# Band attention: whole stacks per transfer, short memsets, both selects on GpSimd, two copies on ScalarE

**Profiler page.** How to read it: one execution, slowest core, us unless ns; L and a number is a source line. 1 busy time by engine, 2 the same in 40 slices (tenths; PEclk the granted TensorE clock), 3 DMA queues, 4 the chain that set the end, 5 groups by cost and what they waited for, 6 DMA issues and landing times. The chain is left out here.

```text
span 2792.3 us, 44683 instructions
## 1 busy us (share of the span) xinstructions
PE 2259.8 (81%) x12108; PEld 1443.1 (52%) x12108; DVE 2020.6 (72%) x5078; ACT 1293.4 (46%) x2291; POOL 895.7 (32%) x631
## 2 busy tenths in 40 slices
PE   7968788779999866977994878888876788888877
PEld 3322222357777524655671656565632566565633
DVE  4658888678888756766765878787834878787844
ACT  4244453446666522433342635454544535354544
POOL 0069999310000232211220615253300516152500
PEclk9879999879999986998997999999998889999989
DMA  1023222122120123011001000000000000000000
GB/s 55 2 92 109 102 90 90 61 63 61 31 61 31 44 86 106 25 36 44 22 10 64 1 1 0 0 0 0 0 23 8 1 1 0 0 0 0 0 1 30
DMA packets 39481, 94.54 MB, mean 34 GB/s; under 512 B 5560, under 2 KB 14032, under 8 KB 38416
## 3 DMA queue, kind: packets, MB, share of 16 engines
q1 hardware_dynamic: 39312, 92.59, 10.3%
HBM read 80.64 MB, written 10.88 MB: 33 GB/s over the span
## 5 line engine op out<-in xcount | busy, mean ns | idle before, releaser
L572 DVE TENSOR_TENSOR_SCAN ms_st<-ms_ring,ms_inp 128x1024 f32<-128x1024 f32 x128 | 289.5, 2284 | 47.8 <-POOL ms_inp L539 35.9
L607 PE MATMUL ms_p_y<-ms_st,k_consts 128*128 128x512 f32 x512 | 258.9, 633 | 76.6 <-DVE ms_st L572 76.4
L539 POOL TENSOR_TENSOR ms_inp<-ms_w,ms_Bb 128x1024 f32<-128x1024 f32 x128 | 296.5, 2377 | 7.4 <-DVE ms_st L572 7.4
L1671 ACT ACTIVATE at_ss<-at_ms,at_nmx 128x128 f32<-128x128 f32 x512 | 169.1, 391 | 223.1 <-DVE at_nmx L1779 223.1
L1847 POOL TENSOR_TENSOR at_oT<-at_oT 128x512 f32<-128x512 f32 x128 | 164.7, 1286 | 335.5 <-DVE at_oT L1717 335.4
L1311 ACT ACTIVATE ba_pT<-ba_p_t 128x512 f32<-128x512 f32 x240 | 131.7, 595 | 234.5 <-PE ba_p_t L1195 234.5
L835 ACT ACTIVATE mo_hid<-mo_p_up,b_gw 128x512 f32<-128x512 f32 x256 | 169.3, 691 | 131.6 <-PE mo_p_up L82 130.8
L1833 POOL TENSOR_TENSOR at_lns<-at_q,d_dc 128x512 f32<-128x512 f32 x128 | 136.5, 1069 | 261.2 <-PE at_bank L1562 258.6
L82 PE MATMUL at_bank<-at_sh_hi,d_qk_w_hi 128*128 128x512 f32 x256 | 143.2, 559 | 94.4 <-DVE at_sh_lo L75 83.8
L1329 DVE CUSTOM_DVE_ANT_0 ba_dump<-ba_p_s,c_cm,ba_gmin 128x256 f32<-128x256 f32 x384 | 163.4, 480 | 77.1 <-PE ba_p_s L1178 74.4
L607 PEld LDWEIGHTS ms_p_y<-ms_st,k_consts 128*128 128x128 f32 x512 | 91.2, 195 | 243.7 <-DVE ms_st L572 170.8
(11 more groups left out here) (243 smaller groups left out, 5390.3 us busy)
## 6 DMA issues: line engine op xcount, KB each, us to landing
ms_Bb<-B_scratch SPq DMA_DIRECT2D x16, 2048.0 KB
mo_wb<-w_scratch SPq DMA_DIRECT2D x8, 2048.0 KB
c_kst<-qk_scratch SPq DMA_DIRECT2D x48, 128.0 KB
c_qx<-qk_scratch SPq DMA_DIRECT2D x192, 32.0 KB
bw_w_full<-in_W SPq DMA_DIRECT2D x2, 2048.0 KB
qk_scratch<-rq_hi SPq DMA_DIRECT2D x16, 256.0 KB
qk_scratch<-rq_lo SPq DMA_DIRECT2D x16, 256.0 KB
c_qx<-ba_mT SPq DMA_DIRECT2D x256, 2.0 KB
```

Source lines behind the costliest of these rows:

```text
L539: nc.gpsimd.tensor_tensor(inp[:, at % NI, :], w[:, c, :], Bb[:, q % 2, i, :], ALU.mult).then_inc(inp_done, 1)
L572: nc.vector.tensor_tensor_scan(st[:, at % NT, :], ring[place(b, k) % ND][:, :], inp[:, at % NI, :], 0.0, ALU.mult, ALU.add).then_inc(st_do ...
L607: last = nc.tensor.matmul(p_y[:, c, a, :], ident, st[:, at % NT, a * TILE:(a + 1) * TILE], start=False, stop=n == NS - 1)
L1671: nc.scalar.activation(pr[:, s, :], ms[:, s % 4, :], ACT.Exp, bias=nmx[:, s:s + 1], scale=-1.0).then_inc(exp_done, 1)
```

**Old kernel.**

| | before |
|---|---|
| time, median of 3 runs | 2805.67 us (2803.05 to 2807.09) |
| profiled execution: its own time | 2794.42 us |
| its span in the profile | 2792.3 us |
| PE, PEld busy | 2259.8, 1443.1 us |
| DVE, ACT, POOL busy | 2020.6, 1293.4, 895.7 us |
| ba_p_s matmul (L1178) first and last start | 1079.4, 1445.8 us |

**Task.**

```python
def _L1_attn_ref(x, qkv_w, out_w):
    EMB = 128
    HEADS = 16
    HEAD_DIM = EMB // HEADS
    BLOCK = 32
    N_GLOBAL = 4
    WINDOW = 128
    ...
    q, k, v = (qkv[0], qkv[1], qkv[2])
    q = q * cos + rotate_half(q) * sin
    k = k * cos + rotate_half(k) * sin
    ...
    blk = i // BLOCK == j // BLOCK
    glob = (i < N_GLOBAL) | (j < N_GLOBAL)
    slide = jnp.abs(i - j) <= WINDOW
    mask = (blk | glob | slide) & (j <= i)
    scores = jnp.einsum('bhqd,bhkd->bhqk', q, k) * scale
    scores = jnp.where(mask[None, None], scores, jnp.finfo(scores.dtype).min)
    attn = jax.nn.softmax(scores, axis=-1)
    out = jnp.einsum('bhqk,bhkd->bhqd', attn, v)
    out = jnp.transpose(out, (0, 2, 1, 3)).reshape(B, S, E)
    return out @ out_w.T
```

**Patch.** A transfer now fills all 26 rows of a group of a stack: the scratch is laid out in the order of the stacks (`[2, 16, 26, T]`), each upper part that a stack wants twice is stored twice (six stores a tile, not four), and the two constant rows of each head are written to the scratch once from an input. The loads of a chunk of queries are 4 issues, not 16, those of a sequence of keys 4, not 12. The maximum's parts are ordered so that 4 issues a tile carry them, not 8, and SyncE issues them ahead of the loads. The memsets are cut into pieces of 1024 columns, some of which move into `rope_qkv`. For tiles with a global part the a = 0 half is masked by a select too, in place of the mask matmul. ScalarE, not VectorE, copies the turned global probabilities and the negated global scores. Semaphore counts follow; some of them are left out below.

```diff
+ROWS = 2 + 3 * DH
 MASKED = -1e30
 MASKED_R = -float(2 ** 100)
 
 
-def load_queries(sp, parts, zeros, qx, n, q_in):
+def load_queries(sp, parts, qx, n, q_in):
 
     for G in range(4):
-        for r, z in enumerate((0, 1, 0)):
-            sp.dma_start(qx[32 * G + 2 + 8 * r:32 * G + 10 + 8 * r, n % RING_Q, 4 * G:4 * G + 4, :],
-                         parts[z, 32 * G:32 * G + 32, n * CHUNK:(n + 1) * CHUNK].rearrange("(e d) n -> d e n", d=DH)
-                         ).then_inc(q_in[n % RING_Q], 16)
-        sp.dma_start(qx[32 * G:32 * G + 2, n % RING_Q, 4 * G:4 * G + 4, :],
-                     zeros[:, :].rearrange("z (e n) -> z e n", e=4)).then_inc(q_in[n % RING_Q], 16)
+        sp.dma_start(qx[32 * G:32 * G + ROWS, n % RING_Q, 4 * G:4 * G + 4, :],
+                     parts[0, 4 * G:4 * G + 4, :, n * CHUNK:(n + 1) * CHUNK].rearrange("e r n -> r e n")
+                     ).then_inc(q_in[n % RING_Q], 16)
 
 
 def load_keys(sp, parts, kst, b, k_in):
 
     for G in range(4):
-        for r, z in enumerate((0, 0, 1)):
-            sp.dma_start(kst[32 * G + 2 + 8 * r:32 * G + 10 + 8 * r, b % 2, :, :],
-                         parts[2 + z, 32 * G:32 * G + 32, b * L:(b + 1) * L].rearrange("(e d) n -> d e n", d=DH)
-                         ).then_inc(k_in[b % 2], 16)
-
-
-def rope_qkv(nc, tag, h, qkv_w, rope, qs, k_first, v, vgc, blk, parts, load_first):
+        sp.dma_start(kst[32 * G:32 * G + ROWS, b % 2, :, :],
+                     parts[1, 4 * G:4 * G + 4, :, b * L:(b + 1) * L].rearrange("e r n -> r e n")).then_inc(k_in[b % 2], 16)
+
+
+def rope_qkv(nc, tag, h, qkv_w, rope, qs, k_first, v, vgc, blk, parts, filled, loads, clears):
 
 
     NT = T // TILE
...
+                    if t in clears:
+                        clear, n = clears[t]
+                        for e in (0, 1) if t % 2 == 0 else (2, 3):
+                            clear(n, e).then_inc(cleared, 1)
 
             @block.sync
             def _(sp):
                 for t in range(NT):
                     sp.wait_ge(lo_done, 2 * t + 2)
-                    for r in range(2):
-                        sp.dma_start(parts[2 * r, :, tile(t)], hi[:, t % 2, r, :]).then_inc(written[t % 2], 16)
-                        sp.dma_start(parts[2 * r + 1, :, tile(t)], lo[:, t % 2, r, :]).then_inc(written[t % 2], 16)
-                    if t == 2:
+                    for r, places in enumerate((((0, hi), (1, lo), (2, hi)), ((0, hi), (1, hi), (2, lo)))):
+                        for place, part in places:
+                            sp.dma_start(parts[r, :, 2 + DH * place:2 + DH * (place + 1), tile(t)], part[:, t % 2, r, :]
+                                         ).then_inc(written[t % 2], 16)
+                    if t in loads:
+                        sp.wait_ge(filled, 32)
                         for j in range(2):
-                            sp.wait_ge(written[j], 64)
-                        load_first(sp)
+                            sp.wait_ge(written[j], 96)
+                        loads[t](sp, cleared)
...
+        def selected(g, a):
+            return a == 1 or g % NI8 > 1
+
         blocks = [(g, s, a) for g in range(NQ) for s in range(4) for a in (0, 1) if a or has_prev(g)]
         number = {key: n for n, key in enumerate(blocks)}
+        cuts = [sum(selected(g, a) for g, s, a in blocks[:n + 1]) for n in range(len(blocks))]
...
-                load_keys(sp, parts, kst, 1, k_in)
                 for t in range(-2, NQ):
-                    if t >= 2 and t % 2 == 0 and t // 2 + 2 < N_CHUNK:
-                        sp.wait_ge(t_done, last_block(t - 1, 3) + 1)
-                        load_queries(sp, parts, zeros, qx, t // 2 + 2, q_in)
-                    if t >= NI8 and t % NI8 == 0 and t // NI8 + 1 < NB:
-                        sp.wait_ge(t_done, last_block(t - 1, 3) + 1)
-                        load_keys(sp, parts, kst, t // NI8 + 1, k_in)
                     if 0 <= t + 1 < NQ:
                         g = t + 1
                         slot, c0 = queries(g)
                         sp.wait_ge(mc_done, g + 1)
-                        for z in range(2):
-                            for G in range(4):
-                                sp.dma_start(qx[32 * G + z:32 * G + z + 1, slot, 4 * G:4 * G + 4, c0:c0 + QT],
-                                             mT[HB * z + 4 * G:HB * z + 4 * G + 4, g % 2, :]).then_inc(m_in[g % 2], 16)
+                        for G in range(4):
+                            sp.dma_start(qx[32 * G:32 * G + 2, slot, 4 * G:4 * G + 4, c0:c0 + QT],
+                                         mT[8 * G:8 * G + 8, g % 2, :]).then_inc(m_in[g % 2], 16)
+                    if t == 0:
+                        load_keys(sp, parts, kst, 1, k_in)
+                    if t >= 2 and t % 2 == 0 and t // 2 + 2 < N_CHUNK:
+                        sp.wait_ge(t_done, last_block(t - 1, 3) + 1)
+                        load_queries(sp, parts, qx, t // 2 + 2, q_in)
+                    if t >= NI8 and t % NI8 == 0 and t // NI8 + 1 < NB:
+                        sp.wait_ge(t_done, last_block(t - 1, 3) + 1)
+                        load_keys(sp, parts, kst, t // NI8 + 1, k_in)
 
             @block.gpsimd
             def _(pool):
@@ -1156,12 +1163,12 @@
                 for b in range(NB):
                     nc.gpsimd.tensor_tensor(kg[:, b, :, :], k_first[:, b, :].unsqueeze(1).to_broadcast([P, HB, NG4]),
                                             head_mask.unsqueeze(2).to_broadcast([P, HB, NG4]), ALU.mult).then_inc(kg_done, 1)
-                for g in range(NQ):
-                    for s in range(4):
-                        n = number[(g, s, 1)]
+                for n, (g, s, a) in enumerate(blocks):
+                    if selected(g, a):
+                        side = 1 if a else -1
                         pool.wait_ge(exp_done, n + 1)
-                        nc.gpsimd.affine_select(out=pT[:, n % RP, :, :], in_=pT[:, n % RP, :, :], pattern=[[0, 4], [1, QT]],
-                                                compare_op=ALU.is_ge, fill=0.0, base=0, channel_multiplier=-1
+                        nc.gpsimd.affine_select(out=pT[:, n % RP, :, :], in_=pT[:, n % RP, :, :], pattern=[[0, 4], [side, QT]],
+                                                compare_op=ALU.is_ge, fill=0.0, base=0, channel_multiplier=-side
                                                 ).then_inc(cut_done, 1)
...
                     kt = g % NI8 - 1 + a
                     if n >= RT:
                         pe.wait_ge(exp_done, n - RT + 1)
-                    if a == 0:
-                        nc.tensor.matmul(p_t[:, n % RT, :], mask_r[:, 2, :].bitcast(F32R),
-                                         mask_r[:, 1 if g % NI8 == 1 else 0, :].bitcast(F32R).unsqueeze(1
-                                         ).to_broadcast([P, 4, QT]), start=True, stop=False)
+                    by_mask = not selected(g, a)
+                    if by_mask:
+                        nc.tensor.matmul(p_t[:, n % RT, :], mask_r[:, 1, :].bitcast(F32R),
+                                         mask_r[:, 0, :].bitcast(F32R).unsqueeze(1).to_broadcast([P, 4, QT]),
+                                         start=True, stop=False)
                     if s == 0 and a == sides(g)[0]:
-                        pe.wait_ge(m_in[g % 2], 128 * (g // 2 + 1))
+                        pe.wait_ge(m_in[g % 2], 64 * (g // 2 + 1))
                     nc.tensor.matmul(p_t[:, n % RT, :], kst[:, g // NI8 % 2, s, kt * QT:(kt + 1) * QT].bitcast(F32R),
-                                     qx[:, slot, s::4, c0:c0 + QT].bitcast(F32R), start=a == 1, stop=True).then_inc(t_done, 1)
+                                     qx[:, slot, s::4, c0:c0 + QT].bitcast(F32R), start=not by_mask, stop=True).then_inc(t_done, 1)
 
                 def values(g, s):
                     if s == 0:
...
                             pe.wait_ge(on_done, g - 1)
                     for a in sides(g):
                         n = number[(g, s, a)]
-                        if a == 0:
+                        if selected(g, a):
+                            pe.wait_ge(cut_done, cuts[n])
+                        else:
                             pe.wait_ge(exp_done, n + 1)
-                        else:
-                            pe.wait_ge(cut_done, 4 * g + s + 1)
                         first = s == 0 and a == sides(g)[0]
                         kt = g % NI8 - 1 + a
                         for G in range(4):
...
+                def copy_global(g):
+                    act.wait_ge(gt_done, globals_before[g + 1])
+                    if globals_before[g - 1] > 0:
+                        act.wait_ge(ag_done, globals_before[g - 1])
+                    nc.scalar.activation(pgT[:, g % 2, :], p_x[0:NH, 0:QT], ACT.Copy).then_inc(gc_done, 1)
+
+                def leave_global(g):
+                    act.wait_ge(sg_done, globals_before[g + 1])
+                    if globals_before[g] > 1:
```

(100 more changed lines are left out.)

12 lines of the change are left out of this document (5 added, 7 removed).

**Outcome.** The edit saved 3.4% of the run time.

The kernel after takes 2708.22 us (median of 4 runs, 2705.38 to 2711.46), the kernel before 2804.36 us beside it (4 runs, 2794.18 to 2807.09): ratio 0.9664, 95% interval 0.9637 to 0.9691, 96 us less. The profiled execution took 2707.2 us, its span is 2705.5 us. The profiled execution of the kernel before (2794.42 us, span 2792.3) is about 10 us shorter than its median, so the spans of the two profiles are only 86.8 us apart.

What follows compares the result with a forecast made beforehand. It took three successive stretches to pay, with TensorE and VectorE both close to full in band attention; 8 + 20 + 40 + 16 = 84 us saved, 88 with the clock, gave 2718 us, range 2695 to 2755.

Steps and rivals of the forecast that it cites:

- The wait for the maximum: Band attention: the turned score matmul's 44.8 us wait; four issues placed before the loads were to give back 40 us.
- The mask matmuls: Band attention: 96 of 112 go, 41 us busy at 426 ns each; a third to a half counted, 16 us.
- The added selects: Band attention: 96 selects cost GpSimd 634 ns each, 61 us, which its 303.2 us of idle time holds.
- The rival that they would slow VectorE: Band attention: selects ahead of the value matmuls slow VectorE as the memset did, for 2830 us; chance of slower 0.03.
- The two copies moved to ScalarE: Band attention: two small copies leaving VectorE relieve it by half a microsecond a tile, counted within the mask matmuls' 16 us.
- The layernorm: Layernorm ahead of band attention: short memsets end VectorE's 10.78 us tensor_scalar; 9 us, less 1 for two fill transfers.
- The rotation stage: Rotation stage: 25 of SyncE's 27.7 us load-only gap come back, less some 5 for memsets and store bytes; 20 us.
- The sum of 84 us: Whole kernel: 8 (layernorm) + 20 (rotation stage) + 40 (maximum's wait) + 16 (mask matmuls and copies) us saved.
- The 4 us for a better kept clock: Whole kernel: the clock somewhat better kept after shorter idle times, raising the saving from 84 to 88 us.

**Why the prediction was right, and which terms were off.**

The main cause of the 96 us is in band attention, which fell from 383.3 to 312.1 us (first score matmul to last turned score matmul, in one profile of each), and there it is that TensorE no longer waits for the small transfer of the row maxima: 44.8 us of waits before, 1.0 after. Parts of the change were undone in this stage. The first two rows build on each other, the next two are each the kernel after with one thing undone:

| step | band attention, us | worth |
|---|---|---|
| kernel after | 312.1 | |
| loads ahead of the maximum's transfers again | 323.2 | 11.1 |
| and these in eight issues again, not four | 328.8 | 5.6 |
| only the mask matmuls back | 330.5 | 18.4 |
| only the two copies back on VectorE | 312.2 | 0.1 |
| kernel before | 383.3 | |

71.2 - 11.1 - 5.6 - 18.4 - 0.1 = 36.0 us are left for the bundled loads: the largest part, but by subtraction, with whatever the parts are worth only together; no run has the old loads alone. Taken together the transfers made 52.8 us of the 71.2 (383.3 - 330.5), since the kernel with the mask matmuls back has everything else of the change.

- **The wait for the maximum: 40 us forecast.** Right in kind, and too small: all three parts of the transfers made 52.8. The prediction gave two reasons, SyncE's order and the number of issues, and missed a third. With the order alone changed in the kernel before, 32.7 us of waits stayed, 13.1 and 13.3 us of them behind two loads of keys. In the kernel after with each load cut into four issues of 26 rows, these two were 4.6 and 4.7 us. What differs is the rate: loads into 8 rows ran at a DMA share of 0.38 to 0.54 and 86 to 124 GB/s, those into 26 rows at 0.79 to 0.87 and 154 to 189 GB/s. A small transfer issued behind 1.5 MB of keys was used only when they were through: with the order alone 14.3 us passed from its first issue to the matmul that needs it, 4.6 of them its own issues, and with the loads of 26 rows 6.1, 2.4 of them issues. The Trainium skill ("DMA: Bandwidth & Descriptors", "Why a DMA increments its semaphore by 16 and not by 1") gives 8 and 13 of 16 engines for 8 and 26 rows, shares of 0.50 and 0.81, which the measured ones fit roughly; that the number of engines is the reason is not shown further.
- **The mask matmuls: 16 us forecast, a third to a half of their busy time.** With the 96 mask matmuls back band attention took 18.4 us more, 45% of their 41 us, or 0.19 us each. That is nearer the distance to the next start in the kernel before than their duration:

```profile
1255.47 0.40 PE L1190 MATMUL ba_p_t<-ba_mask_r 128*128 128x512 f32 x1
1255.70 0.39 PE L1195 MATMUL ba_p_t<-c_qx,c_kst 128*128 128x512 f32 x1
```

- **The added selects: no cost forecast.** They stayed at 634 ns each, GpSimd kept 171.6 us of idle time, and the value matmuls waited for it 0.6 us in all. The rival that they would slow VectorE has no sign: its maxima took 480 ns each before and after.
- **The two copies moved to ScalarE: half a microsecond a tile, counted inside the 16.** They brought nothing: 312.2 and 312.1 us with and without. VectorE still waited 39.5 us for score matmuls in the stage, so half a microsecond less on it probably ends in a longer wait.
- **The layernorm: 8 us forecast, 8.9 measured.** The stall of 10.3 us beside the long memset is gone, and the two added fill transfers delay the start by 1.2 us of issue time and what follows from it.
- **The rotation stage (last tensor_scalar of the layernorm to first score matmul): 20 us forecast, 25 of the 27.7 us in which SyncE issues only loads, less 5; 6.5 measured. This is the step that failed.** Only 3.0 of the 6.5 belong to the stores and loads: band attention opened (its first casts and memsets) 79.0 us after that tensor_scalar before and 76.1 after. The other 3.5 lie behind its opening, in two small casts on VectorE, for which the first score matmul waits and which take as long as the memset of GpSimd beside them: one cast beside each of two memsets before (7.2 us), both beside the first one after (3.7 us). They come with the smaller mask: with the mask matmuls and their mask back the first score matmul was again 7.2 us behind the opening, not 3.7. The prediction had no such term.

  What it had wrong is the worth of the gap. With each load cut into four again, SyncE's load issues took 27.7 us as before the change and the stretch up to the opening 85.2 us, so bundling them is worth about 9 us (9.1 against the kernel after, 8.5 to 11.1 against the five kernels with this stage as after the change), not 25. The rest of the change, the stores above all, then cost about 6 us by subtraction (85.2 - 79.0), near the 5 forecast. In the gap of before the DMA engines had a share of 0.52 and then 0.22, while after the change they are at 0.88 to 1.02 between 1007 and 1030 us, and ScalarE's longest wait for a store only fell from 27.4 to 14.7 us. Three more runs did not shorten the stage beyond its spread: with 4.2 MB of stores less but split and slower loads it took 77.8 us, with all loads behind the last store 77.2 us, and with no memsets in it 79.3 us. So the short memsets do not hold it up, and loads behind the stores give nothing beyond the spread. That the bytes do is argued from the shares and not shown by a run, because the one with fewer store bytes changed the loads too.

The sum of 84 us came out close (86.8 by the profiles) by luck: the rotation stage's 13.5 us too many and band attention's 15 us too few cancel. The 4 us for a better kept clock can't be told from the spread of the runs; the mean granted clock rose from 0.915 to 0.926.

**What to carry to other kernels.**

Where a tiny transfer is on the path, look not only at where it stands in the issuing engine's program and how many issues precede it, but at how fast the data ahead of it move: the DMA share and rate of the windows in which everything waits show whether a big load runs at half of what the engines can do, and here a load that filled 26 rows per issue and not 8 cured that and the issue count together. A gap in which the issuing engine is busy with loads is not worth its length when it closes (here 9 us of 27.7): check the DMA share on both sides of it first. Cut a long memset beside another engine's work into pieces even if the pieces overlap that work as long as the whole did.

**What the runs showed that I had not expected.**

- How long one memset is, and not how much is cleared, decides what VectorE loses. Beside one memset of 10.33 us a tensor_scalar of 0.55 us took 10.78. Twelve memsets of about 0.95 us in its place, 11.61 us in all and next to the same instructions, lengthened single ones to 1.26 us at the most, and the layernorm not at all (one run). The Trainium skill ("SBUF — State Buffer", section "Who interferes with whom") says that a tensor_scalar in a mode that uses two ports contends with GpSimd, and that whichever has the ports they share keeps them for its whole instruction. The trace agrees, since no tensor_scalar lost more than the length of one piece; that this one runs in such a mode is not shown.
- The same loss stands at the opening of band attention, in both kernels, and I had not seen it: two casts of 3.5 to 3.6 us, on which the first score matmul waits, beside memsets of 3.5 to 3.7 us. A cast of 128x512 takes 0.42 us elsewhere. Memsets moved behind the casts might be worth some 3 us more (an estimate: the 3.7 us less two casts of at most 0.42); not tried.
- A full DMA share is not a full rate. The loads split into 18 and 8, or 10 and 16 rows showed a share of 1.06 at 131 to 138 GB/s, those into 26 rows in band attention 0.79 to 0.86 at 154 to 177 GB/s. Why was not tried.
